# Conv and attention hybrid: two-round value visits, a single query/key projection spread by DMA, an adding DMA for the image sum, a float16 convolution

### What is the reference?

```python
x = x + conv3x3(_gn(x), sign(conv_weight))        # group norm, 32 groups
t = tokens(x)                                      # (32, 3136, 64)
n = _ln_t(t)
w = softmax((n @ W_q) @ (n @ W_k).T / sqrt(32))    # 3136 x 3136 for each image
t = t + (w @ (n @ W_v)) @ W_o + b_o + n
n = _ln_t(t)
feat = n.mean(over the images)
g = softmax(feat @ Wr + br)
y = eight experts: relu(bn(n @ W1 + b1)), relu(bn(. @ W2 + b2)), . @ Wo + bo, weighted by g
x = from_tokens(t + y)
```

### Which lines change?

The value visits take two rounds (six blocks of `probs`) at once, and GpSimd adds 128 x 784 elements in one instruction in place of two of 128 x 392; `probs` holds 24 blocks instead of 16. The rest block's add goes from GpSimd to VectorE, as an item of its own. One projection matmul has q, k, q, k weights side by side in its 128 columns and takes the place of one for q and one for k; ScalarE and VectorE write high and low parts into a tile `parts`, and nine DMAs on the SyncE queue spread them to the rows of `qs` and `ks`; the first maximum of an image waits for these. The image sum `feat` is added up by one DMA for each image, with an add, issued by GpSimd. The convolution's input `pad` and weights `conv_st` are float16 instead of float32r, with a factor of 512 moved between them. The constants of the timetable differ.

```diff
-TURN = 1
+TURN = 2
-HELD, SUMS = 16, 8
+HELD, SUMS = 24, 8
...
-VISIT_AT, DOOR = 0.0, 1
-SUM_LAG, APPLY_LAG = 1.22, 3.72
+VISIT_AT, DOOR = 0, 1
+SUM_LAG, APPLY_LAG, REST_LAG = 2.7, 2.81, 10.88
...
-PROJ_AT, PROJ_STEP = 12.23, 3.3
+PROJ_AT, SPREAD_AFTER = 6.12, 5.89
...
-BORDER, LAST_MAX = 58.0, 9.34
+BORDER, LAST_MAX = 58.0, -5.16
...
-            order += [(at + PROJ_AT + PROJ_STEP * (n // 2) + 0.01 * (n % 2), "prepare", "proj", (q, n)) for n in range(4)]
+            order += [(at + PROJ_AT + 0.01 * h, "prepare", "proj", (q, h)) for h in range(2)]
+            if q == CH - 1:
+                order.append((at + PROJ_AT + SPREAD_AFTER, "prepare", "spread", ()))
...
-        conv_st = sb("conv_st", [P, 4, 3, P], F32R)
-        wq_st, wk_st = sb("wq_st", [P, 4, U]), sb("wk_st", [P, 4, U])
+        conv_st = sb("conv_st", [P, 4, 3, P], F16)
+        qk_st = sb("qk_st", [P, 4, U])
+        wq_st, wk_st = (qk_st[:].rearrange("p (a n) u -> p n a u", n=2)[:, n] for n in range(2))
...
-        pad = sb("pad", [P, HW + 2, PADW], F32R)
+        pad = sb("pad", [P, HW + 2, PADW], F16)
...
+        parts = sb("parts", [P, 2, HALF], F16)
...
+                    elif kind == "spread":
+                        sp.wait_ge(m_used, place.m(place.after))
+                        q_hi, k_hi, q_lo, k_lo = (slice(j * U, (j + 1) * U) for j in range(4))
+                        for j, part in enumerate((q_hi, q_lo, q_hi)):
+                            for h in range(2):
+                                sp.dma_start(by_chunk(qs[par], slice(j * U, (j + 1) * U))[:, h], parts[part, h, :].rearrange("p (c i) -> p c i", i=QW)).then_inc(qk_ready, 16)
+                        for j, part in enumerate((k_hi, k_hi, k_lo)):
+                            sp.dma_start(ks[par][j * U:(j + 1) * U, 0:S], parts[part].rearrange("p h n -> p (h n)")).then_inc(qk_ready, 16)
...
                     elif kind == "sum":
-                        c, r = a
...
-                        gp.tensor_tensor(into, one, two, ALU.add).then_inc(sum_part, 1)
-                        gp.wait_ge(p_ready, im.count(QC * KB, first + 3))
-                        gp.wait_ge(sum_part, im.count(QC * (ROUNDS + 1), rounds + c + 1))
-                        add = gp.tensor_tensor(into, into, three, ALU.add)
-                        if r + 1 == ROUNDS:
...
-                            add = gp.tensor_tensor(into[rest], into[rest], probs[rest, HELD, :], ALU.add)
-                        add.then_inc(sum_ready, 1)
+                        c, g = a
+                        first, sums = c * KB + VISIT * g, c * TURNS_OF + g
+                        slot, at = held(c, VISIT * g), sums % (SUMS // TURN) * TURN
+                        one, two, three = (probs[:, slot:slot + VISIT, :].rearrange("p (r n) i -> p n r i", n=GROUP)[:, n] for n in range(GROUP))
+                        into = psum[:, at:at + TURN, :]
+                        gp.wait_ge(p_ready, im.count(QC * KB, first + VISIT - 1))
+                        gp.tensor_tensor(into, one, two, ALU.add).then_inc(sum_part, 1)
+                        gp.wait_ge(p_ready, im.count(QC * KB, first + VISIT))
+                        gp.wait_ge(sum_part, im.count(QC * TURNS_OF, sums + 1))
+                        gp.tensor_tensor(into, into, three, ALU.add).then_inc(sum_ready, 1)
...
-                        gp.wait_ge(xn2_ready, im.count(CH, q + 1))
-                        gp.tensor_tensor(piece(feat, q), piece(feat, q), piece(xn2, q), ALU.add).then_inc(feat_ready, 1)
+                        if q + 1 == CH:
+                            gp.wait_ge(xn2_ready, im.count(CH, CH))
+                            wait(gp, feat_ready, im.count(16, 0))
+                            gp.dma_start(feat[:, 0:HALF], xn2[:], accum_op=ALU.add).then_inc(feat_ready, 16)
...
+                    elif kind == "rest":
+                        c, = a
+                        rest, at = slice(0, S - BLOCKS * P), ((c + 1) * TURNS_OF - 1) % (SUMS // TURN) * TURN + TURN - 1
+                        dve.wait_ge(p_ready, im.count(QC * KB, (c + 1) * KB))
+                        dve.wait_ge(sum_ready, im.count(QC * TURNS_OF, (c + 1) * TURNS_OF))
+                        v.tensor_tensor(psum[rest, at, :], psum[rest, at, :], probs[rest, HELD, :], ALU.add).then_inc(rest_ready, 1)
...
                         if (b, m) == (0, 0):
-                            pe.wait_ge(m_used, place.m(place.use))
+                            pe.wait_ge(qk_ready, im.count(16 * PARTS, PARTS * 16))
...
-                        pe.wait_ge(sum_ready, im.count(QC * ROUNDS, c * ROUNDS + TURN * g + TURN))
+                        if g + 1 == TURNS_OF:
+                            pe.wait_ge(rest_ready, im.count(QC, c + 1))
+                        else:
+                            pe.wait_ge(sum_ready, im.count(QC * TURNS_OF, c * TURNS_OF + g + 1))
...
-                        q, n = a
-                        if n == 0:
+                        q, h = a
+                        if h == 0:
                             pe.wait_ge(xn_ready, im.count(CH, q + 1))
                         wait(pe, m_used, place.m(place.use + 1 - MB))
-                        h, weights = n % 2, (wq_st, wk_st)[n // 2]
                         rows = slice(h * C, (h + 1) * C)
-                        mm(m_bank[place.bank()][:, 0:CW], weights[rows].rearrange("p r u -> p (r u)"), xn[rows, q * CW:(q + 1) * CW], start=True, stop=True).then_inc(m_done, 1)
+                        mm(m_bank[place.bank()][:, 0:CW], qk_st[rows].rearrange("p r u -> p (r u)"), xn[rows, q * CW:(q + 1) * CW], start=True, stop=True).then_inc(m_done, 1)
```

More of the change, by code:

```diff
@@ L42 @@
 KS = 3 * U
+PARTS = 9
 MR = 4
@@ L52 @@
 SHIFT_UNIT = 2048.0
+PAD_UNIT = 512.0
 EXPONENT, HALF_BIAS, INVERSE_BIAS = 0x7F800000, 0x1FC00000, 0x7F000000
@@ L68 @@
 SLOT = QC * BLOCKS
+TURNS_OF = ROUNDS // TURN
 VISITS = SLOT // VISIT
-HELD, SUMS = 16, 8
+HELD, SUMS = 24, 8
 THIRD = 2 * (-(-QW // GROUP))
@@ L73 @@
 VALUE_AFTER = HELD - VISIT
-VISIT_AT, DOOR = 0.0, 1
-SUM_LAG, APPLY_LAG = 1.22, 3.72
[L76 to L79, removed]
-PROJ_AT, PROJ_STEP = 12.23, 3.3
-VALUES_AT = (50.8, 58.0)
-BORDER, LAST_MAX = 58.0, 9.34
-ROW_AFTER = (1.2, 2.2, 3.2, 3.6)
-FETCH_AT, STORE_AT = 60.89, 113.0
+VISIT_AT, DOOR = 0, 1
+SUM_LAG, APPLY_LAG, REST_LAG = 2.7, 2.81, 10.88
+GATHER_AFTER, PROJECT_AFTER, DIVIDE_AFTER, DIVIDE_STEP = -0.19, 2.75, 0.1, 0.73
+STATS_AT, STATS_STEP, PAD_AT, PAD_STEP = 75.86, 2.15, 117.81, 18.09
+PREPARE_AT = (0.39, 2.59, 5.85, 7.59, 11.39, 13.86, 17.16, 25.86, 29.36, 32.79, 36.09, 40.12)
+NORMS_AT = (73.7, 76.5, 79.78, 83.31, 85.67, 88.75, 98.15, 105.7)
+PROJ_AT, SPREAD_AFTER = 6.12, 5.89
+VALUES_AT = (50.8, 58.67)
+BORDER, LAST_MAX = 58.0, -5.16
+ROW_AFTER = (1.2, 2.2, 3.02, 3.46)
+FETCH_AT, STORE_AT = 52.59, 125.04
 def visit_at(n):
@@ L121, in timeline @@
         order.append((c * BLOCKS + BLOCKS - 0.3, "attend", "score", (c, BLOCKS)))
-        for r in range(ROUNDS):
-            order.append((c * BLOCKS + GROUP * (r + 1) - 0.5 + SUM_LAG, "attend", "sum", (c, r)))
+        order.append((c * BLOCKS + BLOCKS + REST_LAG, "attend", "rest", (c,)))
+        for g in range(ROUNDS // TURN):
+            order.append((c * BLOCKS + VISIT * (g + 1) - 0.5 + SUM_LAG, "attend", "sum", (c, g)))
         for g in range(ROUNDS // TURN):
@@ L127, in timeline @@
         order.append((at + GATHER_AFTER, stage, "gather", (c,)))
-        at += VISIT if c else 2 * VISIT
+        at += PROJECT_AFTER
         if stage == "attend" and at >= SLOT:
             at, stage = at - SLOT, "norms"
-        order.append((at + 0.05, stage, "project", (c,)))
+        order.append((at, stage, "project", (c,)))
         order += [(at + DIVIDE_AFTER + DIVIDE_STEP * n + lag, stage, "divide", (c, n)) for n in range(4)]
@@ L218, in wait_apart @@
     engine.sem_inc(passed, 1)
-ACT_LAG = 0.9
+ACT_LAG = 0.41
 def walk(engine, images, lag, step):
@@ L236, in slot @@
                     uses[stage, kind, args] = len(uses)
+                elif kind == "spread":
+                    after[stage, kind, args] = uses[stage, "proj", (CH - 1, 1)] + 1
                 elif kind == "blockmax":
@@ L266, in attention_phase @@
         block, pair = sb("block", [P, P]), sb("pair", [P, P])
-        eps5, turned_to = sb("eps5", [P, 1]), sb("turned_to", [P, 1])
-        conv_st = sb("conv_st", [P, 4, 3, P], F32R)
-        wq_st, wk_st = sb("wq_st", [P, 4, U]), sb("wk_st", [P, 4, U])
+        eps5, pad_eps, turned_to = sb("eps5", [P, 1]), sb("pad_eps", [P, 1]), sb("turned_to", [P, 1])
+        conv_st = sb("conv_st", [P, 4, 3, P], F16)
+        qk_st = sb("qk_st", [P, 4, U])
+        wq_st, wk_st = (qk_st[:].rearrange("p (a n) u -> p n a u", n=2)[:, n] for n in range(2))
         wv_st = sb("wv_st", [P, 2, U])
@@ L324, in attention_phase @@
             sem(n) for n in ("conv_done", "mean_done", "sq_ready", "var_done", "rstd_ready", "xn_ready", "base_ready"))
-        sum_part, sum_ready = sem("sum_part"), sem("sum_ready")
```

(51 more changed lines are left out.)

### What did one profiled run look like?

One profiled execution on the slowest core, in us unless ns is written; L12 is line 12 of the kernel. 1 busy time (PEld: TensorE's weight loads), 2 busy tenths in 40 slices (PEclk: granted clock), 3 DMA queues, 4 the chain that ended last, 5 costly groups with the idle time before them and its releaser, 6 DMA issues. The chain is left out here.

```text
span 6947.9 us, 134742 instructions
## 1 busy us (share of the span) xinstructions
PE 6511.7 (94%) x50614; PEld 2527.3 (36%) x50614; DVE 5098.1 (73%) x9427; ACT 4385.8 (63%) x9744; POOL 5480.8 (79%) x5746
## 2 busy tenths in 40 slices
PE   6999999999999999999999999999999997999999
PEld 2333333333333333333333333333333332444443
DVE  6877777777777777777777777777777762666665
ACT  2566666666666666666666666666666664666665
POOL 3889999989989999999989999989899995222232
PEclk8999999999999999999999999999999997999999
DMA  1011111111111111110011111111100001444443
GB/s 31 15 24 24 24 25 24 24 24 24 24 24 24 24 24 24 24 24 18 21 24 24 24 24 24 24 24 24 24 23 19 17 11 48 104 105 104 106 106 93
DMA packets 239720, 248.61 MB, mean 36 GB/s; under 512 B 164584, under 2 KB 222320, under 8 KB 234976
## 3 DMA queue, kind: packets, MB, share of 16 engines
q1 hardware_dynamic: 226784, 214.29, 12.7%
q0 software_dynamic: 12288, 25.71, 1.8%
HBM read 162.30 MB, written 77.18 MB: 34 GB/s over the span
## 5 line engine op out<-in xcount | busy, mean ns | idle before, releaser
L695 ACT ACTIVATE probs<-bank 128x392 f32<-128x392 f32 x6400 | 2793.8, 497 | 1660.9 <-PE bank L748 1649.3
L542 DVE TENSOR_REDUCE part_max<-bank 128x1 f32<-128x448 f32 x5600 | 3175.4, 611 | 450.4 <-PE bank L741 440.6
L450 POOL TENSOR_TENSOR psum<-psum,probs 128x392 f32<-128x392 f32 x2048 | 2083.5, 1017 | 324.5 <-ACT probs L695 35.8
L447 POOL TENSOR_TENSOR psum<-probs 128x392 f32<-128x392 f32 x2048 | 2088.0, 1020 | 158.3 <-ACT probs L695 147.9
L741 PE MATMUL bank<-ks,qs 96*128 96x448 f16 x5600 | 2012.6, 360 | 119.7 <-DVE part_max L542 102.8
L757 PE MATMUL bank<-probs,vs 128*32 128x392 f32 x12288 | 1788.3, 512 | 142.4 <-POOL psum L450 89.1
L748 PE MATMUL bank<-qs,ks 98*128 98x392 f16 x6400 | 1825.6, 334 | 36.4 <-ACT probs L695 33.6
L759 PE MATMUL bank<-psum,ones 128*32 128x392 f32 x4096 | 1761.0, 512 | 0.0
L741 PEld LDWEIGHTS bank<-ks,qs 96*128 96x128 f16 x5600 | 541.5, 97 | 1613.2 <-DVE part_max L542 1073.2
L1068 ACT ACTIVATE h<-l_bank,xin 128x392 f32<-128x392 f32 x1024 | 637.9, 673 | 416.4 <-PE l_bank L1162 416.4
L748 PEld LDWEIGHTS bank<-qs,ks 98*128 98x128 f16 x6400 | 603.6, 98 | 745.2 <-ACT probs L695 306.4
(11 more groups left out here) (150 smaller groups left out, 6182.8 us busy)
## 6 DMA issues: line engine op xcount, KB each, us to landing
xin<-in_x_dram SPq DMA_DIRECT2D x64, 784.0 KB, 8.3
xs<-x_dram SPq DMA_DIRECT2D x512, 98.0 KB, 2.6
xpk<-in_x_dram SPq DMA_DIRECT2D x64, 392.0 KB, 12.5
t_dram<-t SPq DMA_DIRECT2D x32, 784.0 KB, 3.4
x_dram<-xn SPq DMA_DIRECT2D x32, 784.0 KB, 5.1
res<-t_dram SPq DMA_DIRECT2D x256, 98.0 KB, 2.7
out_dram<-fin POOLq DMA_DIRECT2D x256, 98.0 KB, 2.8
qs<-row_parts SPq DMA_DIRECT2D x1536, 0.2 KB
```

The costliest lines, as they stand in the source:

```text
L447: gp.tensor_tensor(into, one, two, ALU.add).then_inc(sum_part, 1)
L450: add = gp.tensor_tensor(into, into, three, ALU.add)
L542: v.tensor_reduce(part_max[:, b, m:m + 1], m_bank[place.bank()][:, 0:MW], AX.X, ALU.max).then_inc(m_used, 1)
L695: s.activation(probs[:, held(c, k), :], s_bank[n % 3][:, 0:2 * QW], ACT.Exp, scale=scale).then_inc(p_ready, 1)
```

### What were the times without the change?

| what | value |
| --- | --- |
| median time (lowest to highest of 3) | 6947.04 us (6941.26 to 6948.65) |
| span of the profiled execution | 6947.9 us |
| TensorE (PE) busy | 6511.7 us, 94% |
| GpSimd (POOL) busy | 5480.8 us, 79% |
| VectorE (DVE) busy | 5098.1 us, 73% |
| ScalarE (ACT) busy | 4385.8 us, 63% |
| GpSimd sums, L447 and L450 | 2088.0 and 2083.5 us, 1020 and 1017 ns each |
| mean granted TensorE clock | 0.982 |

### What did the forecast say?

TensorE, 947 of 1000 us busy, was taken to bound the image phase. Some 11 us of 178 saved an image, less about 1 us given back, made 10 us for 32 images, 320 us: 6625 us, between 6500 and 6800.

### What happened to the run time?

Change in run time: -0.19%.

The changed kernel takes 6933.94 us (6931.27 to 6940.09) against 6946.47 us before: ratio 0.9981, interval 0.9973 to 0.9989. The forecast was 6625 us. Of the 320 us that were to be won, some 12 came.

What follows compares the result with a forecast made beforehand.

Steps and rivals of the forecast that it cites:

- The bound: In the image phase, TensorE sets the time at 947 of 1000 us busy, with GpSimd next at 905.
- The sum on TensorE: Visits, projections and convolution on TensorE get shorter, together by some 11 us of 178 for each image.
- Two-round visits: Value visits on TensorE: 64 an image become 32, each entering and leaving costing about 0.2 us, saving 6 us.
- Projection: q and k projections on TensorE: eight pairs an image become four, saving 3 us.
- Convolution: Convolution matmuls on TensorE, 48 an image, drop from 0.2 to 0.17 us each in float16, saving 1.5 to 2 us.
- GpSimd did not take over: GpSimd loses 12 of its 161 us an image and stays near 149 in a slot of 167, not the bound.
- VectorE is not quite even: VectorE wins eight remainder subtractions and gets eight rest adds, which was forecast as about even.
- the term for the spread: The spread's DMAs, awaited by an image's first maximum, and coarser sums give back about 1 us an image.
- The rival that was named: TensorE idles over 11 us more an image at the maxima, time about 7000 us; slower had chance 0.09.
- its two reasons: Before TensorE's maxima: the nine spread DMAs land late, and the rest add on VectorE holds the maxima behind it.

### Why was the prediction wrong?

**The main cause.** In the changed kernel TensorE, which runs in order, stops once for each image for the DMAs that spread q and k to their rows: 274 us in all, 8.8 us each in the 30 stops from 200 to 5600 us. It then works for some 6 us at half clock. With all row maxima reading a constant tile, so that none waits for the spread (the output is then not the reference's), the kernel took 6621.8 us, against 6933.9 as changed and 6948.9 for the kernel before, run beside it. So the rest of the change wins 327 us, and the stop takes back 312. The wait itself is 274 us; with the wait filled by dummy matmuls, so that the clock falls later and less, the kernel took 6880.4 us, which puts some 54 us or more to the clock. The two add up to 328, 16 more than came back; with the stop taken away TensorE also waits 26 us longer for VectorE's reductions of the maxima (146 instead of 120 us).

**The bound was right.** The prediction held TensorE, 947 of 1000 us busy, to be what sets the image phase, with GpSimd next. With the stop taken away the time fell by 4.7% and TensorE was 961 of 1000 us busy.

**The sum on TensorE was right in its terms, and in its total partly by luck.** It forecast 11 us an image gross, from three terms; without the stop 327 / 32 = 10.2 us came out. Two-round visits: entering and leaving was to cost 0.2 us, 6 us an image; the timeline has a two-round visit at 1.46 us against two of 0.80, 0.14 us saved inside, and the entry, about 0.1 us (the maximum ahead of a visit holds TensorE 0.29 us, one inside a run 0.20), is paid once too. The Trainium skill, page "TensorEngine Tiling (Array Packing)", section "Key Properties", says that changing the tiling mode drains TensorE; the trace agrees, in that the gap shows at the edges of a visit and not between its rounds (0.33 us from record to record, as in a full-array product). Projection: 3 us were forecast, 3.4 were measured: with the second matmul and the direct writes put back the kernel took 6730.0 us, 108 more than with the constant maxima. Convolution: 1.5 to 2 us were forecast; twelve matmuls went from 2.40 to 2.06 us, so 48 give 1.4 us. No run took the visits or the convolution alone, so these two stand on the traces. Counted there from start to start over whole images between 1200 and 3030 us, with waits left out, the kernel with constant maxima spends 5.4 us an image less than the kernel before on visits and maxima, 3.9 less on projections and 1.4 less on the convolution, 10.7 in all.

Two more differences, in no term of the prediction, nearly cancel. TensorE's waits at the visits, almost all of them for GpSimd's sums, fell by 135 us, 4.2 us an image; and in the stretch just counted the scores took 3.4 us an image more, for a reason that no run shows. The waits stand in these groups of TensorE over the whole execution, of the kernel before and of the one with constant maxima:

```profile
L757 PE MATMUL bank<-probs,vs 128*32 128x392 f32 x12288 | 1788.3, 512 | 142.4 <-POOL psum L450 89.1 <-POOL psum L456 50.5
...
L777 PE MATMUL bank<-probs,vs 128*32 128x392 f32 x12288 | 1592.1, 509 | 7.1 <-DVE psum L618 5.0 <-POOL psum L471 2.2
```

**GpSimd did not take over, as forecast.** It was put at 149 us an image; with the stop removed it is 843 of 1000 us in an image of some 167, or 141. Beside the moved work, an add of 784 elements takes 1.87 us where two of 392 took 2.04.

**VectorE is not quite even.** Eight remainder subtractions of about 0.56 us go, but the eight rest adds that come take 1 us each in the mean, 3.5 us an image more than given back. The mean hides two kinds: over the whole execution the median add takes 0.56 us and the longest 2.2. Of the eight in one image of the changed kernel, five took 0.55 or 0.56 us; the other three, of 1.4 to 1.9 us, started while a GpSimd add was running and ended 0.4 us after it. It costs little: VectorE is 831 of 1000 us busy without the stop, and TensorE's waits for its maxima are 146 us there against 103 before, 1.3 us an image.

**The step that failed is the term for the spread**: "I give back about 1 us for the spread's DMAs, which the first maximum awaits, and coarser sums". It measured 312 us, 9.8 us for each of 32 images. The number had no row behind it. What it left out was in the diff and in the kernel before: nine issues on one queue, and a queue that also carries the row DMAs. Each of these issues holds the SyncE queue about 0.6 us, so the nine take 5.9 us before the last one starts on its way, and about 3 us more until it has landed. This makes 9 us from the last part to the first maximum even with an empty queue. The eight row DMAs of an earlier group stand ahead of it in the queue: they wait for a GpSimd item that ends 1.0 us after the parts are ready, and then take 4.9 us of their own. Sending the spread ahead of them brought the kernel to 6741.5 us and the wait from 8.8 to 3.0 us an image: two thirds of the wait is the place in the queue, one third the spread's own length. In both kernels the fetch of an image's input is issued right behind the spread. No run moved it, so its part in the 3 us of landing stays open, and none placed the maxima later in the timetable.

**The rival that was named came nearly true.** TensorE idling over 11 us more an image was given as the strongest way to the other side, with a time of 7000 us; the stop is worth 9.8 us. One of its two reasons holds, the late DMAs; the other hardly does: the rest add waited 3.1 us in 2000 us for GpSimd's sum, and TensorE's waits for the maxima rose from 103 to 120 us in all. The chance of 0.09 for it was too small for a transfer on which the bounding engine waits in order and for which no duration was read; a time about the same, which is what came, had been given 0.04. Its pieces into q are 196 float16 elements, so 392 bytes and not 196; nothing in the sum hangs on that.

**The half clock was not in the sum.** It about doubled the time of the first work after a stop on TensorE: the rounds of a visit there started 0.65 us apart instead of 0.33. The Trainium skill, page "TensorE: Matmul & The Clock Gate", Part 1, says that the engine is throttled by default and released by activity. The trace agrees: 1.00 while busy, 0.50 at the end of the 8.6 us stop and for some 6 us of work after it, then 1.00.

The spread, taken as one part of the change, is a loss as it stands: with the direct writes in its place, and the second matmul that they need, the kernel took 6730.0 us, 204 us less.

### What carries over to other kernels?

When a copy inside an engine's step is replaced by DMAs, price the chain and not the copy: the work already in the issuing queue at that moment, the number of issues times the time of one, and the landing of the last, against the time until the first reader. If the reader is the engine that bounds the kernel and runs in order, lateness is lost in full, and the clock can add to it: here 274 us of waiting were worth 312. Busy time that falls while the span does not says to look for one new long wait: sort the waits by their longest, and see whether it recurs once for each unit of work.

### What did the runs show of the hardware that was not expected?

A DMA issue held the SyncE queue 0.6 us whether it carried a row of 0.2 KB or 196 KB of k (eight row issues in 4.88 us, three k issues in 1.88 us). Not every issue is that short: two of the input fetch, a little behind the spread, took 4.03 us together, and no run shows why. Forty dummy matmuls in a wait of the bounding engine, which do nothing, made the program 54 us faster; the wait itself did not get shorter (7.73 us of dummies and 2.32 of waiting at one stop, against 8.57), so the clock is the difference that the rows show in their favour. The clock can also fall behind a short stop: after 2.3 us without work it read 1.00 until the end of the stop and 0.72 over the next 6 us, with TensorE at work. A VectorE add of two tensors that started at 3100.54 during a GpSimd add (3100.17 to 3102.04) took 1.91 us, against 0.55 for the same add at 3226.00, where no GpSimd instruction was running as it started.
